# Ten pairs of row maxima in a first-stage turn instead of six, with masks and normalisations moved between engines

**Trace summary.** How to read it: one execution, slowest core, us unless ns; L and a number is a source line. 1 busy time by engine, 2 the same in 40 slices (tenths; PEclk the granted TensorE clock), 3 DMA queues, 4 the chain that set the end, 5 groups by cost and what they waited for, 6 DMA issues and landing times.

```text
span 4007.6 us, 68256 instructions
## 1 busy us (share of the span) xinstructions
PE 3584.0 (89%) x26634; PEld 1366.7 (34%) x26634; DVE 3332.2 (83%) x6697; ACT 2557.1 (64%) x3330; POOL 543.0 (14%) x1183
## 2 busy tenths in 40 slices
PE   6999888888899988888889988888888998888888
PEld 3664222222466422222256632222225663222222
DVE  4788999997488899999648889999955888999995
ACT  2334878778333587777833358778783336877877
POOL 4332000000233100000023310000003331000000
PEclk9999999999999999999999999999999999999999
DMA  1000000000000000000000000000000000000000
GB/s 50 16 15 19 1 12 1 11 6 1 14 14 15 19 1 12 1 11 6 1 15 16 14 18 1 11 3 9 6 1 17 15 13 15 1 12 11 1 6 6
DMA packets 43376, 41.95 MB, mean 10 GB/s; under 512 B 8112, under 2 KB 42800, under 8 KB 43056
## 3 DMA queue, kind: packets, MB, share of 16 engines
q1 hardware_dynamic: 43056, 37.57, 2.9%
HBM read 20.78 MB, written 16.78 MB: 9 GB/s over the span
## 4 chain that ended last, share of the span: by engine, by line
PE 67%; DVE 18%; ACT 10%; issue 3%; POOL 1%; ACTq 0%; DVEq 0%; POOLq 0%
PE bank L1449 19%; PE bank L1336 15%; DVE mx L958 14%; ACT am L708 8%; PE bank L1151 3%; PE bank L1264 3%; PE bank L1275 3%; PE bank L1257 3%; PE bank L1439 2%; PE bank L1325 2%; PE bank L1191 2%; PE bank L1138 2%; PE bank L1214 2%; PE bank L1206 2%; PE bank L1494 1%
## 5 line engine op out<-in xcount | busy, mean ns | idle before, releaser
L958 DVE TENSOR_REDUCE mx<-bank 128x1 f32<-128x512 f32 x4096 | 2568.6, 682 | 116.1 <-PE bank L1336 109.2
L708 ACT ACTIVATE am<-bank 128x1024 f32<-128x1024 f32 x2048 | 1973.9, 1023 | 492.9 <-PE bank L1439 487.0
L1449 PE MATMUL bank<-am,v 128*32 128x512 f32 x8192 | 1094.4, 606 | 3.3 <-ACT am L708 2.3
L1336 PE MATMUL bank<-k,q 48*128 48x512 f16 (+2 forms) x4224 | 798.3, 380 | 258.3 <-DVE mx L958 247.8
L1439 PE MATMUL bank<-q,k 50*128 50x512 f16 x4096 | 663.7, 379 | 64.3 <-ACT am L708 40.5
L1336 PEld LDWEIGHTS bank<-k,q 48*128 48x128 f16 x4224 | 198.6, 92 | 1380.3 <-DVE mx L958 1229.0
L526 POOL TENSOR_TENSOR qrows<-mmax,per_unit 128x8 f16<-128x8 f32 x128 | 29.5, 230 | 2371.3 <-DVE mmax L966 2371.3
L1439 PEld LDWEIGHTS bank<-q,k 50*128 50x128 f16 x4096 | 201.2, 95 | 345.3 <-ACT am L708 202.1
L1449 PEld LDWEIGHTS bank<-am,v 128*32 128x32 f32 x8192 | 161.8, 108 | 262.9 <-issue 243.6
L849 DVE TENSOR_TENSOR am<-bank,causal 128x512 f32<-128x512 f32 x256 | 158.9, 682 | 32.1 <-PE bank L1191 32.1
L564 ACT ACTIVATE phik<-bank 128x256 f32<-128x256 f32 x64 | 24.6, 384 | 235.5 <-PE bank L1151 235.5
(11 more groups left out here) (174 smaller groups left out, 3346.9 us busy)
## 6 DMA issues: line engine op xcount, KB each, us to landing
xin<-in_L_attn_x_dram SPq DMA_DIRECT2D x64, 128.0 KB, 2.0
xres_dram<-xn2T SPq DMA_DIRECT2D x64, 128.0 KB, 1.7
yt<-xres_dram SPq DMA_DIRECT2D x16, 512.0 KB, 3.8
out_dram<-yt SPq DMA_DIRECT2D x16, 512.0 KB, 2.9
wqkv<-in_L_attn_W_qkv_dram SPq DMA_DIRECT2D x1, 768.0 KB, 5.3
wu<-in_L_ffn_Wu_dram SPq DMA_DIRECT2D x2, 256.0 KB, 4.7
wve<-in_L_ffn_Wv_dram SPq DMA_DIRECT2D x2, 256.0 KB, 4.9
woe<-in_L_ffn_Wo_dram SPq DMA_DIRECT2D x1, 512.0 KB, 5.2
```

What stands on the lines that cost most here:

```text
L708: a.activation(probs[step % PROBS_RING][:, 2 * pair:2 * pair + 2, :], score_banks(entry), ACT.Exp, scale=HD ** -0.5).then_inc(s["s_read"], 1)
L958: v.reduce_max(mx[pu % MAX_RING][:, side, r:r + rows, column:column + 1] if rows == 1 else mx[pu % MAX_RING][:, side, r:r + rows, column], ...
L1336: last = mm(banks_of_sides[side][:, i * wide:(i + 1) * wide], q1[half, jj, at:at + P], k1[half, jj // 2, key:key + wide], start=True, stop ...
L1449: last = mm(banks[HB * h:HB * (h + 1), O_BANK, :], v1[:, kc, grp % KV, :], probs[step % PROBS_RING][:, h, :], start=kc == 0, stop=kc == KC ...
```

**Old kernel.**

| what | value |
| --- | --- |
| median of three runs | 4011.29 us |
| profiled execution, its own time | 4009.46 us |
| span of the profile | 4007.6 us |
| TensorE (PE) busy | 3584.0 us, 89% |
| VectorE (DVE) busy | 3332.2 us, 83% |
| ScalarE (ACT) busy | 2557.1 us, 64% |
| GpSimd (POOL) busy | 543.0 us, 14% |
| mean granted clock of TensorE | 0.991 |
| VectorE's reductions, line 958 | 4096 of about 682 ns, 2568.6 us |
| ScalarE's exponentials, line 708 | 2048 of 1023 ns, 1973.9 us |

**Reference program.**

```python
xn = layernorm(x)
q, k, v = split(xn @ W_qkv);  phi = elu + 1
numer = einsum(phi(q), cumsum(phi(k) * v));  denom = einsum(phi(q), cumsum(phi(k))) + 1e-6
x = x + (numer / denom) @ W_out + (xn @ (ternary(weight) * alpha).T + bias)
xn = layernorm(x)
attn = softmax((xn @ Wq + bq) @ (xn @ Wk + bk).T / 4)          # 2048 x 2048 per head
w = softmax(top2(xn @ gate_w))
x = x + (attn @ (xn @ Wv + bv)) @ Wo + bo + sum_over_top2(w * ((silu(xn @ Wu) * (xn @ Wv_e)) @ Wo_e))
```

**Patch.** The first-stage turns 5 to 15 take ten pairs of maxima each, the tail after them seven, so 117 pairs are done in the first stage and 395 stay for the second. Apart from the first 512 keys, a pair is now four rows of 128 queries against one key tile of 128. Of the four causal masks of a tile two stay on VectorE; for the other two ScalarE copies the product out of PSUM and GpSimd multiplies by the mask. The two normalisations go from one VectorE instruction to two ScalarE instructions each (subtract, then scale; the sign is turned back where the transposed tile is copied), and the gate's weights go from VectorE to GpSimd. The order within a turn is new on all four engines, and TensorE's waits follow the new order of the banks.

```diff
-LAST_KEYS = {13: [(pu, r, 2, S - 512, 256, 3) for pu in range(2) for r in (0, 2)],
-             14: [(pu, 0, 4, S - 256, 128, 4) for pu in range(2)],
-             15: [(pu, 0, 4, S - 128, 128, 5) for pu in range(2)]}
-EARLY_FROM, SLOTS = 5, 6
-WHOLE = [max_block(pu, r, c) for c, pus in ((0, 6), (1, 6), (2, 4)) for pu in range(pus) for r in range(RB)]
-EARLY_BY_TURN = {i: WHOLE[(i - EARLY_FROM) * SLOTS:(i - EARLY_FROM + 1) * SLOTS] for i in range(EARLY_FROM, 15)}
-EARLY_BY_TURN.update({15: LAST_KEYS[13] + WHOLE[60:62], 16: LAST_KEYS[14], 17: LAST_KEYS[15]})
+def key_tile(pu, t):
+
+    return pu, 0, RB, t * P, P, 1 + t - RB
+
+
+OPEN = MAX_RING
+EARLY_FROM, SLOTS = 5, 10
+SOON = [max_block(pu, r, 0) for pu in range(OPEN) for r in range(RB)] + [key_tile(pu, t) for t in range(RB, TILES) for pu in range(OPEN)]
+SLOTS_OF = {**{i: SLOTS for i in range(EARLY_FROM, TILES)}, TILES: 5, TILES + 1: 2}
+
+
+def early_plan():
+
+    plan, left = {}, list(SOON)
+    for i, slots in SLOTS_OF.items():
+        ready = sorted((one for one in left if one[3] + one[4] <= (i - 1) * P and one[1] + one[2] <= i - 2),
+                       key=lambda one: one[0] > 1)
+        plan[i] = ready[:slots]
+        left = [one for one in left if one not in plan[i]]
+    return plan
+
+
+EARLY_BY_TURN = early_plan()
 EARLY = [(i, slot) for i in sorted(EARLY_BY_TURN) for slot in range(len(EARLY_BY_TURN[i]))]
 EARLY_TILES = [EARLY_BY_TURN[i][slot] for i, slot in EARLY]
-MAXIMA = [max_block(pu, r, c) for pu in range(2, PUS) for r in range(RB) for c in range(KBLOCKS)
-          if max_block(pu, r, c) not in EARLY_TILES]
+BLOCKS = SOON + [max_block(pu, r, c) for pu in range(OPEN, PUS) for r in range(RB) for c in range(KBLOCKS)]
+MAXIMA = sorted((one for one in BLOCKS if one not in EARLY_TILES), key=lambda one: one[0])
 MTILES = len(MAXIMA)
...
-    return (((a, 0), (f, 2)), ((f, 3), (f, 0)), ((a, 2), (a, 3)), ((f, 0), (f, 1)), ((a, 3), (f, 3)), ((a, 1), (f, 0)))[slot]
+    return (((f, 3), (f, 0)), ((a, 3), (f, 1)), ((a, 2), (a, 0)), ((a, 1), (f, 3)), ((f, 0), (f, 2)), ((a, 3), (a, 2)), ((a, 1), (f, 3)), ((a, 3), (a, 2)), ((f, 0), (a, 0)), ((f, 0), (a, 3)))[slot]
...
+                def mask_rest(t, r):
+
+                    j, n = t % W, upto(b, t)
+                    pool.wait_ge(s["am_raw"], (n - 1) * 2 + (r - 1))
+                    rows = am_rows[j][:, r, :, :, :]
+                    g.tensor_tensor(rows, rows, causal[:].unsqueeze(1).unsqueeze(1).broadcast_to([P, C, 2, P]), ALU.mult
+                                    ).then_inc(s["am_rest"], 1)
+
...
+                def gates(t):
+
+                    j, n = t % W, upto(b, t)
+                    pool.wait_ge(s["edv"], n)
+                    g.tensor_scalar(gt[j][:, 2:3], gt[j][:, 1:2], 1.0, 2.0, ALU.add, ALU.mult).then_inc(s["gsum"], 1)
+                    pool.wait_ge(s["gsum"], n)
+                    g.tensor_tensor(gt[j][:, 3:4], gt[j][:, 2:3], minus_one[:], ALU.pow).then_inc(s["w1st"], 1)
+                    pool.wait_ge(s["w1st"], n)
+                    g.tensor_tensor(gt[j][:, 4:5], gt[j][:, 3:4], gt[j][:, 1:2], ALU.mult).then_inc(s["w2nd"], 1)
+                    pool.wait_ge(s["topf"], n)
+                    g.tensor_scalar(g1[j][:], expert_no[:], top8f[j][:, 0:1], gt[j][:, 3:4], ALU.is_equal, ALU.mult).then_inc(s["g1"], 1)
+                    pool.wait_ge(s["w2nd"], n)
+                    g.tensor_scalar(g2[j][:], expert_no[:], top8f[j][:, 1:2], gt[j][:, 4:5], ALU.is_equal, ALU.mult).then_inc(s["g2"], 1)
+                    pool.wait_ge(s["g1"], n)
+                    pool.wait_ge(s["g2"], n)
+                    g.tensor_tensor(g1[j][:], g1[j][:], g2[j][:], ALU.add).then_inc(s["gw"], 1)
 
...
+                def take_products(t):
+
+                    j, n = t % W, upto(b, t)
+                    for r in range(2, 4):
+                        act.wait_ge(s["at_ps"], (n - 1) * 4 + (r + 1))
+                        a.activation(am_rows[j][:, r, :, :, :], bk_(j, r).rearrange("p (c i q) -> p c i q", c=C, i=2), ACT.Copy
+                                     ).then_inc(s["am_raw"], 1)
+
+                def center_x(t):
+
+                    j, n = t % W, upto(b, t)
+                    act.wait_ge(s["mv"], n)
+                    if is_tile(t - 2):
+                        act.wait_ge(s["at_ps"], (n - 2) * 4)
+                    a.activation(xn[j][:], xin[j][:], ACT.Identity, scale=-1.0, bias=mv[j][:, 0:1]).then_inc(s["xc"], 1)
+
+                def normal_x(t):
+
+                    j, n = t % W, upto(b, t)
+                    act.wait_ge(s["xc"], n)
+                    act.wait_ge(s["rstd"], n)
+                    a.activation(xn[j][:], xn[j][:], ACT.Copy, scale=rstd[j][:]).then_inc(s["xn"], 1)
+
+                def center_x1(t):
+
+                    j, n = t % W, upto(b, t)
+                    act.wait_ge(s["mv2"], n)
+                    a.activation(xn2[j], x1[j][:], ACT.Identity, scale=-1.0, bias=mv2[j][:, 0:1]).then_inc(s["x1c"], 1)
+
+                def normal_x1(t):
+
+                    j, n = t % W, upto(b, t)
+                    act.wait_ge(s["x1c"], n)
+                    act.wait_ge(s["rstd2"], n)
+                    a.activation(xn2[j], xn2[j], ACT.Copy, scale=rstd2[j][:]).then_inc(s["xn2"], 1)
 
...
                 def mask(t):
 
                     j, n = t % W, upto(b, t)
-                    for r in range(4):
+                    for r in range(2):
...
                 for i in range(-2, TILES):
+                    early(i, 0)
+                    early(i, 1)
+                    if is_tile(i):
+                        turn_keys(i)
+                    if is_tile(i - 2):
+                        project_hidden(i - 2)
                     if is_tile(i):
                         chunk_state(i)
-                    if is_tile(i - 2):
-                        project_hidden(i - 2)
                     if is_tile(i - 1):
                         turn_x1(i - 1)
+                    early(i, 2)
+                    early(i, 3)
+                    early(i, 4)
+                    if is_tile(i - 1):
+                        experts_u(i - 1)
                     if is_tile(i):
-                        turn_keys(i)
+                        chunk_products(i)
                     if is_tile(i + 1):
                         turn_x(i + 1)
-                    early(i, 0)
                     if is_tile(i - 1):
                         project_x1(i - 1)
-                    if is_tile(i):
-                        chunk_products(i)
-                    if is_tile(i - 1):
-                        experts_u(i - 1)
-                    early(i, 1)
+                    early(i, 5)
+                    early(i, 6)
                     if is_tile(i + 1):
                         project_kv(i + 1)
-                    early(i, 2)
+                    early(i, 7)
+                    early(i, 8)
+                    if is_tile(i):
+                        chunk_output(i)
                     if is_tile(i + 1):
                         project_q(i + 1)
                     if is_tile(i):
-                        chunk_output(i)
-                        add_tern(i)
-                    early(i, 3)
-                    if is_tile(i):
                         to_tokens(i)
+                    early(i, 9)
                     if is_tile(i - 1):
                         experts_v(i - 1)
-                        query_rows(i - 1)
                     if is_tile(i):
                         turn_output(i)
-                    early(i, 4)
+                    if is_tile(i - 1):
+                        key_rows(i - 1)
+                    if is_tile(i):
+                        add_tern(i)
+                        project_output(i)
                     if is_tile(i - 1):
                         turn_hidden(i - 1)
-                    if is_tile(i):
-                        project_output(i)
-                    early(i, 5)
-                    if is_tile(i - 1):
-                        key_rows(i - 1)
+                        query_rows(i - 1)
                 project_hidden(TILES - 2)
+                early(TILES, 0)
+                early(TILES, 1)
                 turn_x1(TILES - 1)
-                early(TILES, 0)
                 project_x1(TILES - 1)
+                early(TILES, 2)
                 experts_u(TILES - 1)
-                early(TILES, 1)
+                early(TILES, 3)
                 experts_v(TILES - 1)
                 key_rows(TILES - 1)
+                early(TILES, 4)
                 query_rows(TILES - 1)
                 turn_hidden(TILES - 1)
```

More of the change, by code:

```diff
@@ L242, in two_layers @@
         rden1 = sb("rden_1", [P, RB, G])
-        mx = [sb(f"mx{i}", [P, 2, RB, KBLOCKS + 2]) for i in range(MAX_RING)]
+        mx = [sb(f"mx{i}", [P, 2, RB, 1 + TILES - RB]) for i in range(MAX_RING)]
         mmax = [sb(f"mmax{i}", [P, 2, RB]) for i in range(MAX_RING)]
@@ L498, in weigh_experts @@
```

(208 more changed lines are left out.)

189 lines of the change are left out of this document (100 added, 89 removed).

**Predicted.** TensorE was taken to stay the first stage's bound, with VectorE fullest in the second. Per sequence -40 + 28 = -12 us, -48 in all, gave 3963 us, range 3880 to 4045.

**Outcome.** The kernel now needs 1.7% less time.

The kernel after takes 3941.01 us (3937.59 to 3942.52, four runs) against 4011.32 us before (four runs beside it): a ratio of 0.9826, 95% interval 0.9814 to 0.9837. That is 70.3 us less, or 17.6 us for each of the four sequences. The profiled execution has a span of 3940.6 us, 67.0 less than that of before.

The account below looks back on a forecast made before the run.

Parts of the forecast that it names:

- Second stage: Stage beside the exponentials: 47 of 442 pairs of maxima fewer per sequence, taken to save 40 us per sequence.
- bounds of 25 and 58 us: Saving per sequence from 47 pairs: 0.54 us each if nothing evens out between steps, 1.245 if VectorE's whole work counts.
- the floor of the short step: In the later stage, a step with one pair can be no shorter than ScalarE's two exponentials, about 1.95 us.
- A turn with pairs: First-stage turn with ten pairs: 22.1 us against 20.11, TensorE still the bound; eleven turns cost 22 us.
- The packed turn: First-stage turn on TensorE without waits: four more pairs at 0.32 us each lengthen it to about 21.4 us.
- VectorE's load in the turn: First stage: eight reductions more, two masks, normalisations and gates fewer, so VectorE is busy some 20.2 us, close behind TensorE.
- The tail and the turns without pairs: First stage: the fuller tail and the emptier turns cost about 6 us per sequence.
- The strongest way to a slower kernel: First stage: moved work leaves TensorE waiting, turn 24.5 us, only 35 us won back, about 4,080 us; slower 0.22.

**Why the prediction was right, and which of its terms were off.**

The forecast was 3963 us, in a range of 3880 to 4045, faster with a chance of 0.70; measured were 3941.01 us, 70 less than before where 48 were forecast.

The main cause of the measured outcome is that a pair of maxima (two score blocks of 128 x 512, computed by TensorE and reduced by VectorE) costs about 0.72 us in the second stage, and that each of the four pairs added to a turn of the first stage costs about half of that. With 48 pairs left out of the kernel before the time fell by 137.4 us, 0.716 a pair. With the whole of the change but six pairs in a turn the time was 4010.5 us, the same as before; the step from six pairs to ten there took 32.0 us off the second stage of a sequence and put 16.1 onto the first. The rest of the change (masks, normalisations and gates moved, new order) wins nothing by itself. It helps to make room: with two masks put back on VectorE, 32 of the 70 us were lost. Ten pairs in the turn of the kernel before were not run, nor the normalisations, the gates or the order put back one by one, so what each of these has in the rest stays open.

- **Second stage, forecast -40 us a sequence, measured -33.6.** That fewer pairs shorten its steps was right. Forecast were bounds of 25 and 58 us and a value between, which allowed for some evening out of VectorE's work between steps. Measured is the case in which nothing evens out: a step with two pairs stays at 2.49 us, one that loses a pair becomes 1.75 us. What was off is the floor of the short step. It was put at the 1.95 us of ScalarE's two exponentials, but ScalarE catches up with the wait that it had in the long step, and TensorE's own work fills the 1.75; so 47 x 0.74 = 35 us instead of 25. The trace of the kernel before already had such a step with one pair, from 708.52 to 710.27 us (TensorE's timeline; L1439 scores, L1449 product with the values, L1336 a pair):

```profile
708.52 0.60 PE L1439 MATMUL bank<-q,k 50*128 50x512 f16 x4
709.05 1.06 PE L1449 MATMUL bank<-am,v 128*32 128x512 f32 x8
710.05 0.39 PE L1336 MATMUL bank<-k,q 48*128 48x512 f16 x2
710.27 0.38 PE L1439 MATMUL bank<-q,k 50*128 50x512 f16 x2
```

- **A turn with pairs, forecast 22.1 us, measured 20.85.** This is the term that was mis-sized most: 22 us were set down for eleven turns, and 8.1 came. TensorE did stay the bound, busy for all of the 20.85 us. The packed turn was put at 21.4 us, with each further pair at 0.32 us, and 0.7 was added for waits that didn't come. The 0.32 us were read from a pair standing alone between other matmuls. In the new turn the ten pairs stand in five groups. TensorE's timeline of the kernel after shows three of them (start, us, line, count; L1500 is the pairs, 8 matmuls each); the other two, at 249.18 and 251.64 us, are again of two pairs:

```profile
234.94 0.40 PE L1500 MATMUL bank<-k,q 48*128 48x128 f16 x8
235.26 1.99 PE L1432 MATMUL bank<-wve,xn2T 128*128 128x512 f32 x4
...
240.29 0.62 PE L1500 MATMUL bank<-k,q 48*128 48x128 f16 x16
240.84 0.44 PE L1278 MATMUL bank<-ident,phik 128*128 128x128 f32 x2
...
243.67 0.84 PE L1500 MATMUL bank<-k,q 48*128 48x128 f16 x24
244.44 1.98 PE L1420 MATMUL bank<-wu,xn2T 128*128 128x512 f32 x4
```

The next work starts 0.32 us after a single pair, 0.55 after two, 0.77 after three: about 0.22 for each pair behind the first. The ten take 0.32 + 3 x 0.55 + 0.77 = 2.74 us, the six single ones of before 6 x 0.32 = 1.92. The difference, 0.82, is close to the 0.74 us by which the turn grew.

- **VectorE's load in the turn, forecast 20.2 us, measured 20.06.** That the numbers agree is luck. The terms set down (17.87, eight reductions more at 0.62, two masks less at 0.68, about 2 less for normalisations and gates) add up to 19.5 and not to 20.2, and what brings the measured load close to that is a subtraction on VectorE that took 0.97 us instead of 0.42 in these turns, which no term held. That VectorE is close behind TensorE was right: the two masks put back, 1.2 us, made the turn 1.09 us longer.
- **The tail and the turns without pairs, forecast about 6 us, measured 8.8** (16.9 less 8.1). Most of it, 7.1, is five times the growth of the turn without pairs, 18.14 to 19.56 us, where nothing fills the longer chain. TensorE's timeline of the kernel after, in a turn without pairs:

```profile
99.46 0.44 PE L1396 MATMUL bank<-ident,osb 128*128 128x128 f32 x2
101.12 1.96 PE L1420 MATMUL bank<-wu,xn2T 128*128 128x512 f32 x4 [1.22 <-ACT xn2T L706]
```

L1396 transposes the normalised tile, L1420 is the experts' first product; TensorE waits 1.22 us between them for ScalarE's copy (L706). In a turn with pairs three pairs stand at this place. With two masks put back on VectorE the turn without pairs was 0.69 us shorter, so about half of its 1.42 us comes from the masks' new way; what the normalisations, the gates and the new order have of the rest was not told apart.

- **The strongest way to a slower kernel** (TensorE waiting for ScalarE and GpSimd, a turn of 24.5 us) did not come to pass where it was feared: such waits exist in the turns without pairs, and in those with ten, where TensorE is busy for all of the 20.85 us, the pairs fill them. Its price of about 4,080 us is a little low: 48 us more in the turns, 35 less in the second stage and the 6 of the tail make 4,087.

The errors of the two large terms went opposite ways: 6 us too much won in the second stage, 11 too much lost in the first. That the sum missed by less than 6 us a sequence is in part luck.

The Trainium skill, in Perfetto Trace Analysis, section Optimization Strategy, says that a kernel whose most-contended engine changes over time may gain by interleaving its regimes. The trace agrees: VectorE's work taken out of the stage that it bounds (94.20 of 100 us busy before, 90.32 now) was laid into the turns that TensorE bounds (VectorE 17.87 of 20.11 us before, 20.06 of 20.85 now).

**What to carry to other kernels.**

The price of a piece of work is that of the stage in which it stands: here the same pair cost 0.72 us beside the exponentials, nothing in a turn with idle time of 1.58 us, and 0.32 us once that was filled. So an offload that wins nothing by itself can be worth its cost when it makes room for work from a fuller stage; measure it with the room empty and filled. Where a stage has long and short steps, price a removal by the difference of the two steps in the trace (here 0.74 us, in the trace before the change already), rather than by the busy time of the engine or by the limit of another one.

**What the hardware showed unexpectedly.**

VectorE's subtraction of the queries' low parts (two inputs in SBUF, 128 x 256) took 416 ns in the mean before and 725 ns after. From the timeline of the kernel after in a turn with ten pairs:

```profile
236.78 1.04 POOL L552 TENSOR_TENSOR am<-am,g 128x512 f32<-128x512 f32 x1
...
237.14 0.97 DVE L1027 TENSOR_TENSOR qrows<-qkv,qrows 128x256 f16<-128x256 f32 x1
```

There it starts while GpSimd's multiplication (236.78 to 237.82 us) is under way, and takes 0.97 us. In a turn without pairs, where it starts ahead of that multiplication, it took 0.42; with six pairs in a turn instead of ten the mean was 417 ns. The Trainium skill, in SBUF — State Buffer, section Who interferes with whom, says that a VectorE instruction with two SBUF inputs contends with a GpSimd instruction that reads SBUF. The trace agrees in the length, 0.55 us more when the two meet, though no run here moved that instruction alone. With six pairs in a turn another VectorE instruction of the same part, the cast of the experts' numbers (128 x 8), grew instead, from 164 ns in the mean to 518: in one turn it starts 0.02 us after a GpSimd addition and takes 0.73 us. In the turn with ten pairs the longer subtraction did not stop TensorE, which was busy throughout.

A normalisation was one instruction of 410 or 437 ns on VectorE and became two of 494 to 508 ns on ScalarE; the mask of one product was 682 ns on VectorE and became a copy of 594 ns on ScalarE and 1271 ns on GpSimd. The work grew, and moved to where time was free.
